# Image 1's q, k and values made ahead of the first maxima, and image 0's low parts made by VectorE

**Profiler page.** How to read it: one execution, slowest core, us unless ns; L and a number is a source line. 1 busy time by engine, 2 the same in 40 slices (tenths; PEclk the granted TensorE clock), 3 DMA queues, 4 the chain that set the end, 5 groups by cost and what they waited for, 6 DMA issues and landing times.

```text
span 1734.7 us, 33327 instructions
## 1 busy us (share of the span) xinstructions
PE 1680.9 (97%) x12402; PEld 677.8 (39%) x12402; DVE 1456.1 (84%) x2414; ACT 1368.5 (79%) x2480; POOL 337.7 (19%) x411
## 2 busy tenths in 40 slices
PE   4999999999999999999999999999999997699999
PEld 2333333333333333333333333333333332355555
DVE  4899999999999999999999999999999991455552
ACT  1288888888888888888888888888888887566664
POOL 4101111111111111111111112121211011322220
PEclk8599999999999999999999999999999998799999
DMA  6133333333333333333333333333333301233332
GB/s 118 24 45 57 56 59 56 59 56 59 54 60 54 60 55 60 55 60 53 61 53 62 53 62 52 50 52 51 51 50 53 51 18 48 87 99 107 105 109 73
DMA packets 58817, 106.17 MB, mean 61 GB/s; under 512 B 33184, under 2 KB 33952, under 8 KB 58656
## 3 DMA queue, kind: packets, MB, share of 16 engines
q1 hardware_dynamic: 56352, 95.66, 32.3%
q10 hardware_dynamic: 2304, 8.39, 1.2%
HBM read 34.48 MB, written 9.06 MB: 25 GB/s over the span
## 4 chain that ended last, share of the span: by engine, by line
PE 91%; DVE 4%; DMA 1%; SPq 1%; POOL 1%; issue 1%; ACT 1%; DVEq 0%; ACTq 0%; POOLq 0%
PE psum L619 30%; PE psum L590 26%; PE psum L603 12%; PE psum L685 6%; PE psum L528 4%; DVE maxes L877 4%; PE psum L657 2%; PE psum L658 2%; PE psum L659 2%; PE psum L565 2%; PE psum L520 2%; PE psum L702 1%; DMA k_stack<-k_low 0%; POOL rms_out L500 0%; PE psum L540 0%
## 5 line engine op out<-in xcount | busy, mean ns | idle before, releaser
L877 DVE TENSOR_REDUCE maxes<-psum 128x1 f32<-128x512 f32 x2048 | 1277.4, 683 | 107.7 <-PE psum L590 105.6
L794 ACT ACTIVATE probs<-psum 128x512 f32<-128x512 f32 x2048 | 1109.3, 597 | 194.0 <-PE psum L603 168.9
L590 PE MATMUL psum<-k_stack,q_stack 62*128 62x512 f32 x2048 | 772.3, 458 | 8.3 <-DMA k_stack<-k_low 4.7
L603 PE MATMUL psum<-q_stack,k_stack 64*128 64x512 f32 x2048 | 752.9, 451 | 1.0 <-ACT probs L794 0.9
L619 PE MATMUL psum<-probs,values 128*32 128x256 f32 (+1 forms) x6912 | 620.2, 431 | 0.5 <-ACT probs L794 0.5
L590 PEld LDWEIGHTS psum<-k_stack,q_stack 62*128 62x128 f32 x2048 | 317.2, 188 | 523.6 <-DVE maxes L877 434.8
L603 PEld LDWEIGHTS psum<-q_stack,k_stack 64*128 64x128 f32 x2048 | 305.0, 185 | 14.3 <-ACT probs L794 9.0
L619 PEld LDWEIGHTS psum<-probs,values 128*32 128x32 f32 x6912 | 136.1, 108 | 310.6 <-issue 231.1
L417 POOL CAST parts<-neg_max 128x16 fp32r<-128x16 f32 x64 | 12.7, 198 | 534.9 <-DVE neg_max L856 534.9
L685 PE MATMUL psum<-probs,inv_den 128*128 128x512 f32 x256 | 116.5, 598 | 0.0
L803 ACT ACTIVATE probs<-psum,params_sb 128x512 f32<-128x512 f32 x128 | 82.2, 686 | 20.9 <-PE psum L659 14.8
(11 more groups left out here) (82 smaller groups left out, 998.2 us busy)
## 6 DMA issues: line engine op xcount, KB each, us to landing
q_stack<-q_high SPq DMA_DIRECT2D x128, 128.0 KB, 3.7
k_stack<-k_high SPq DMA_DIRECT2D x128, 128.0 KB, 5.2
x_sb<-in_x SPq DMA_DIRECT2D x16, 512.0 KB, 7.0
q_stack<-q_low SPq DMA_DIRECT2D x64, 128.0 KB, 6.3
k_stack<-k_low SPq DMA_DIRECT2D x64, 128.0 KB, 7.0
q_stack<-rows SPq DMA_DIRECT2D x512, 2.0 KB
attn<-raw SPq DMA_DIRECT2D x128, 64.0 KB, 2.3
inv_den<-inv_den_rows SPq DMA_DIRECT2D x128, 64.0 KB, 2.3
```

The source lines that it names most:

```text
L590: nc.tensor.matmul(psum[:, BANKS + tile % BANKS, :], q_stack[used, place, p, chunk % 4, chunk // 4, :], k_stack[used, place, p, HALF * key ...
L603: nc.tensor.matmul(psum[:, tile % BANKS, :], k_stack[used, place, p, 128 * chunk:128 * chunk + 128], q_stack[used, place, p, :, t, :], sta ...
L794: nc.scalar.activation(probs[:, tile % 8, :], psum[:, tile % BANKS, :], ACT.Exp, scale=SCALE).then_inc(probs_ready, 1)
L877: nc.vector.tensor_reduce(maxes[:, chunk // 4, j, 4 * p + chunk % 4, key_half:key_half + 1], psum[:, BANKS + max_tile(u, s, k) % BANKS, :] ...
```

**Starting point.**

- time, median of 3 (lowest to highest): 1737.22 us (1735.89 to 1737.3)
- profiled execution, its own time: 1736.72 us
- span of the profile: 1734.7 us
- PE busy: 1680.9 us, 97%
- DVE busy: 1456.1 us, 84%
- ACT busy: 1368.5 us, 79%
- POOL busy: 337.7 us, 19%
- PE's share of the chain that ended last: 91%
- mean granted clock of TensorE: 0.977 of full speed

**Computes.**

```python
g = group_norm(x, 32 groups) * norm_w + norm_b
qkv = einsum('oc,bcl->bol', qkv_w, g) + qkv_b        # 8 heads, 16 channels each
weight = softmax(einsum('bhct,bhcs->bhts', q*scale, k*scale), axis=-1)
h = einsum('bhts,bhcs->bhct', weight, v)
x = x + proj_w @ h + proj_b
h = gelu(rmsnorm2d(x, norm1_w));  x = x + conv_w @ h + conv_b
h = gelu(ffn_w1 @ rmsnorm2d(x, norm2_w) + ffn_b1);  out = x + ffn_w2 @ h + ffn_b2
```

**Change tried.** All four q and k products of image 0 stand in one place (b = -2, second half, step 2), followed by its two groups of values; those of image 1 stand in one place too (b = -1, second half, step 2), directly in front of the first maximum. Image 1's products go to banks 0, 1, 2 and 6 without a wait between them. For image 0, GpSimd makes only the high parts, and VectorE makes the low parts. Steps whose side job is gone split the multiplication with the values in two, as other steps without one do.

```diff
...
 SIDE_STEPS = ((1, 3, 5, 7, 9, 13), (1, 5, 9, 13))
 LAST_PROJ = (0, 15)
+FIRST_BANKS = ((0, 1, 2, 3), (0, 1, 2, 6))
+PROLOGUE = len(FIRST_BANKS)
+
 (NORM_W, NORM_B, Q_B, K_B, PROJ_B, RMS1_W, CONV_B, RMS2_W, FFN_B2, V_B, FFN_B1) = range(11)
 PARAMS = FFN_B1 + HB
...
             return {None: range(STEPS), 0: range(2), 1: range(2, 7), 2: range(7, 13), 3: range(13, STEPS)}[part]
-        def fills(b):
-
-            return is_number(b) and b == -2
-
         def qk_bank(c, n):
-
-            return psum[:, n, :] if c == 0 else misc
+            return psum[:, FIRST_BANKS[c][n], :] if c < PROLOGUE else misc
+
+        def prologue_image(b, half, s):
+
+            return b + 2 if half == 1 and s == 2 and 0 <= b + 2 < PROLOGUE else None
         weights_in, x_in = sem("weights_in"), [sem(f"x_in{n}") for n in range(EARLY_X)]
...
                 pool.wait_ge(qk_full, 4 * c + 2 * n + 2)
                 at_least(pool, stack_in, c * (2 * 16 * STACK_DMAS))
                 nc.gpsimd.tensor_copy(high[:, :], full[:, :]).then_inc(qk_high, 1)
+                if c == 0:
+                    return
                 pool.wait_ge(qk_high, 2 * c + n + 1)
                 nc.gpsimd.tensor_tensor(out=low[:, :], in0=full[:, :], in1=high[:, :].bitcast(fp32),
                                         op=ALU.subtract).then_inc(split_done, 1)
...
             def qk_product(c, n):
                 weight, t = ((wq, 0), (wq, 1), (wk, 0), (wk, 1))[n]
-                if n > 0 and c > 0:
+                if c >= PROLOGUE and n > 0:
                     pe.wait_ge(qk_full, c * 4 + n)
                 nc.tensor.matmul(qk_bank(c, n), weight[:, :], hid[:, HALF * t:HALF * t + HALF],
                                  start=True, stop=True).then_inc(qk_ready, 1)
...
             def side_jobs(b, parity, half, s):
                 c = b + 2
-                if (half, s) == LAST_K and has_image(b + 1):
+                if (half, s) == LAST_K and b + 1 >= PROLOGUE and has_image(b + 1):
                     qk_product(b + 1, 3)
                 if (half, s) == GROUP_MEAN and (has_image(c) or has_image(b + 1)):
                     at_least(pe, qk_full, images_until(b + 1) * 4)
                 if (half, s) == GROUP_MEAN and has_image(c):
+                    at_least(pe, v_full, min(b + 2, PROLOGUE) * 2)
                     pe.wait_ge(gn_stats, b + 3)
                     nc.tensor.matmul(misc[:, 0:1], group_mean[:, :], mean_var[:, 0:1],
                                      start=True, stop=True).then_inc(gn_mean, 1)
-                if (half, s) == VALUES[0] and has_image(b + 1):
+                if (half, s) == VALUES[0] and b + 1 >= PROLOGUE and has_image(b + 1):
                     if has_image(c):
                         pe.wait_ge(mean_taken, b + 3)
                     values_of(b + 1, 0)
...
                     at_least(pe, v_full, b * 2 + 3)
                     pe.wait_ge(gn_mix, b + 3)
                     nc.tensor.matmul(misc[:, 0:1], group_mean[:, :], g_mix, start=True, stop=True).then_inc(gn_group, 1)
-                if (half, s) == VALUES[1] and has_image(b + 1):
+                if (half, s) == VALUES[1] and b + 1 >= PROLOGUE and has_image(b + 1):
                     if has_image(c):
                         pe.wait_ge(gn_var, b + 3)
                     pe.wait_ge(v_full, b * 2 + 3)
...
                             pe.wait_ge(proj_taken, b * 2 - 1)
                         nc.tensor.matmul(misc, wp[:, :], attn[:, HALF * t:HALF * t + HALF],
                                          start=True, stop=True).then_inc(proj_ready, 1)
-                if half == 1 and s in QK_STEPS and has_image(c):
+                if prologue_image(b, half, s) is not None:
+                    pe.wait_ge(hid_ready, c + 1)
+                    at_least(pe, qk_full, c * 4)
+                    for n in range(4):
+                        qk_product(c, n)
+                    at_least(pe, gn_var, c + 1)
+                    values_of(c, 0)
+                    pe.wait_ge(v_full, c * 2 + 1)
+                    values_of(c, 1)
+                if half == 1 and s in QK_STEPS and c >= PROLOGUE and has_image(c):
                     n = QK_STEPS.index(s)
                     if n == 0:
                         pe.wait_ge(hid_ready, b + 3)
...
                         at_least(pe, v_full, images_until(b + 1) * 2)
                         at_least(pe, proj_taken, images_until(b - 1) * NT)
                     qk_product(c, n)
+
+            def has_job(b, half, s):
+
+                spared = {0: (LAST_K, *VALUES), -1: ((1, QK_STEPS[0]), (1, QK_STEPS[1]), (1, QK_STEPS[2]))}.get(b, ())
+                return s in SIDE_STEPS[half] and (half, s) not in spared
             def wait_for_bank(tile, freed):
...
                 u = b * 2 + half
                 for s in steps_of(part):
-                    broken = s in SIDE_STEPS[half] or b == IMAGES and (half, s) == LAST_PROJ
+                    broken = has_job(b, half, s) or b == IMAGES and (half, s) == LAST_PROJ
                     middle = 2 if s % NK == 1 and not broken else 1
                     for k in range(4):
                         maximum_scores(u, s, k)
                         if has_unit(u):
                             scores(u, 2 * parity + half, s, k)
-                        if k == 1 and broken:
+                        if k == 1 and (broken or b < 0):
                             side_jobs(b, parity, half, s)
                         if k == middle and not broken:
                             weigh_before(u, parity, half, s, 0, QUARTER)
...
                 nc.scalar.activation(full[:, HALF * (n % 2):HALF * (n % 2) + HALF], qk_bank(c, n), ACT.Identity,
                                      bias=params[:, bias:bias + 1]).then_inc(qk_full, 1)
+            def take_values(c, part):
+                act.wait_ge(v_ready, c * 2 + (part + 1))
+                nc.scalar.copy(values[:, c % 2, 4 * part:4 * part + 4, :, 0:CH],
+                               misc.rearrange("p (k h i) -> p k h i", k=4, i=CH)).then_inc(v_full, 1)
+
             def side_jobs(b, parity, half, s):
                 u = b * 2 + half
-                if (half, s) == LAST_K and has_image(b + 1):
+                if prologue_image(b, half, s) is not None:
+                    for n in range(4):
+                        take_qk(b + 2, n)
+                    for part in range(2):
+                        take_values(b + 2, part)
+                if (half, s) == LAST_K and b + 1 >= PROLOGUE and has_image(b + 1):
                     take_qk(b + 1, 3)
                 if (half, s) == GROUP_MEAN and has_image(b + 2):
                     act.wait_ge(gn_mean, b + 3)
...
                 if (half, s) == GROUP_VAR and has_image(b + 2):
                     act.wait_ge(gn_group, b + 3)
                     nc.scalar.activation(g_var, misc[:, 0:1], ACT.Identity, bias=gn_eps).then_inc(gn_var, 1)
-                if (half, s) in VALUES and has_image(b + 1):
-                    part = VALUES.index((half, s))
-                    act.wait_ge(v_ready, b * 2 + 3 + part)
+                if (half, s) in VALUES and b + 1 >= PROLOGUE and has_image(b + 1):
                     at_least(act, pv_done, u * STEPS)
-                    nc.scalar.copy(values[:, 1 - parity, 4 * part:4 * part + 4, :, 0:CH],
-                                   misc.rearrange("p (k h i) -> p k h i", k=4, i=CH)).then_inc(v_full, 1)
+                    take_values(b + 1, VALUES.index((half, s)))
                 for t in range(NT):
                     if (half, s) == proj_step(b, t) and has_image(b - 1):
                         act.wait_ge(proj_ready, (b - 1) * NT + (t + 1))
                         nc.scalar.activation(attn[:, HALF * t:HALF * t + HALF], misc, ACT.Identity,
                                              bias=out_bias[:, :]).then_inc(proj_taken, 1)
-                if half == 1 and s in QK_STEPS and has_image(b + 2):
+                if half == 1 and s in QK_STEPS and b + 2 >= PROLOGUE and has_image(b + 2):
                     take_qk(b + 2, QK_STEPS.index(s))
             def slot(b, parity, half, part=None):
...
                 nc.vector.memset(settle, 0.0)
                 nc.vector.bn_aggr(mean_var[:, :], stats[:, :, :].rearrange("p a b -> p (a b)")).then_inc(gn_stats, 1)
+            def first_rests(n, full, high, low):
+
+                dve.wait_ge(qk_high, n + 1)
+                nc.vector.tensor_tensor(out=low[:, :], in0=full[:, :], in1=high[:, :].bitcast(fp32),
+                                        op=ALU.subtract).then_inc(split_done, 1)
+
             def side_jobs(b, parity, half, s):
                 if half == 1 and has_image(b + 3):
...
                         statistics(b + 3, s // 9)
                     if s == 13:
                         statistics_of_both(b + 3)
-                if half == 0 and fills(b) and s == 0:
+                if b == -2 and half == 1 and s == 15:
+                    first_rests(0, q_full, q_high, q_low)
```

(2 more changed lines are left out.)

**After the run.** The edit hardly moved the run time (-0.35%).

| | before | after |
|---|---|---|
| median of 7 runs each (lowest to highest) | 1737.22 us (1735.70 to 1738.67) | 1730.50 us (1729.05 to 1732.96) |
| ratio after to before, 95% interval | | 0.9965 [0.9955, 0.9975] |
| span of the profile | 1734.7 us | 1728.9 us |
| mean granted clock of TensorE | 0.977 | 0.979 |

The kernel is 0.35% faster, 6.7 us between the medians (4.3 to 7.8 by the interval).

The account below looks back on a forecast made before the run. VectorE's maxima were taken to pace the start, TensorE to bound the kernel behind it. Terms: +5.5 - 5.4 + 0.7 - 2.9 = -2.1 us, giving likeliest 1735.1 us, range 1732.0 to 1738.6.

Parts of the forecast that it names:

- The gaps: Between image 0's first maxima: three VectorE idle times of about 1.8 us, at image 1's products, removed, 5.4 us saved.
- time saved at the start reaches the end: Behind the start the kernel is bound by TensorE, so time saved early should reach the end; no separate size.
- The work in front of the first maxima: Before the first maximum: TensorE does all image 1's products and values; first maxima at about 40.3 us, 5.5 later.
- Image 1's normalised image: Before image 1's products: ready at 30.4 us instead of 31.4, GpSimd making no low parts there.
- The four products: Image 1's q and k products ahead of the first maxima: 3.78 us a pair, less overlap, 6.9 us.
- The two groups of values: Image 1's values: about 3 us ahead of the maxima, with a copy between; removed from image 0's loop, 0.93 each.
- the clock's rise behind the products: Ahead of the first maxima: products reckoned at 3.78 us a pair, value groups afterwards at 1.16 us each, not 2.08.
- The low parts made by VectorE bring nothing on this path: On the path to the first maxima: no gain, as the stacks would land long before 40 us.
- A wait for the rows of maxima: At the first scores: without gaps they come so soon after the row DMAs that 0.7 us of waiting is added.
- The work taken out of image 0's loop: In image 0's loop: fourth product and two value groups removed, together 2.9 us saved.
- The fourth product: In image 0's loop: 2.08 us at the half clock, credited 1.0, since other work then fills the stretch before the rise.

**Why the prediction was right in its direction and wrong in its size.**

**The main cause.** Three q and k products of image 1 stood between the first 52 maxima, where VectorE sets the pace (0.60 us a tile); each left VectorE idle for 1.7 to 1.8 us. With those three made ahead, and nothing else of image 1 moved, the kernel took 1731.28 us, ratio to before 0.9967 [0.9954, 0.9979]; the whole change took 1730.50, 0.9965 [0.9955, 0.9975]. With the three put back between the maxima and the rest left moved it took 1734.27, 0.9985 [0.9976, 0.9995]; the loss is not the full 5.6 us, because the first maximum then came 2.6 us sooner. With all of image 1's work put back, it took 1737.51, no gain at all. In the traces the stretch from the first maximum to the first scores (the second use of the scores, for the exponential) fell from 37.37 to 31.73 us. The products are free where they now stand, because TensorE had idled there: before, it waited 4.7 us for the last DMA into the stacks that the scores are made from. With the three products alone ahead it still waited 0.79 us.

**The gaps, forecast at -5.4 us: right.** They gave 5.64 with the whole change and 5.5 alone. The prediction also said that time saved at the start reaches the end; the trace is 6.17 us ahead by step 13 of image 0, and the whole span is 5.8 us shorter.

**The work in front of the first maxima, forecast at +5.5 us: the step that failed most.** The first maxima were forecast for 40.3 us and came at 37.86, so the change cost 3.1 us there. Two terms were mis-sized. Image 1's normalised image was forecast for 30.4 and the products on it began at 29.52: 0.9 sooner. The four products were reckoned at the half clock, 6.9 us, and took 5.5 (29.52 to 35.04, where the values begin), since the granted clock rose from 0.50 to 1.00 at about 33.5, in their midst. The two groups of values took 2.8 us (to 37.86; forecast 3). The prediction had put the clock's rise behind the products. That it came within them was not luck of one profile: in the five profiles with three or four of these products in a row ahead of the maxima, the rise came 3.2 to 4.9 us after the first of them began.

**"The low parts made by VectorE bring nothing on this path": right for the stacks, too small for GpSimd.** With image 1's work back in its old places the first maximum came at the same 19.79 us after image 0's first product, although the low parts were issued 0.6 us sooner. But GpSimd's queue also holds image 1's group statistics. The prediction counted this in its 1.0 us for the normalised image; it came 1.9 us sooner than before (31.4 to 29.5). With the low parts back on GpSimd the statistics came after them, image 1's first product came 1.42 us later, and the kernel took 1733.57 us. Whether the three products alone would bring as much with the low parts left on GpSimd was not run. An estimate from these traces: they would begin at 15.95 us after image 0's first product and take 4.7, which is 0.8 us past the stacks' arrival.

**A wait for the rows of maxima (the DMAs that bring the finished maxima to the scores), forecast at +0.7 us: none.** With the gaps gone the maxima ran on into the first scores at their pace of 0.6 us a tile, and no wait shows there.

**The work taken out of image 0's loop, forecast at -2.9 us: about right, plus a gift of the clock.** The traces show 1.91 + 0.91 + 0.80 = 3.6 us. The two groups of values account for 1.7 (forecast 1.9). The fourth product was credited with 1.0, and 1.91 was seen. That difference is the clock's: it rose 4.9 us after the first scores in the profile after, and 7.1 in the profile before. Profiles without that product in the loop took 9.14, 9.80, 10.76 and 11.05 us from the first scores to the group mean of step 3, for a rise after 4.9, 6.6, 8.8 and 9.2 us: roughly 0.4 us for each microsecond that the rise is later. At the rise of the profile before, that line gives 10.1, and the product's own price is 11.05 - 10.1, about 0.9 us, an estimate. The three other profiles with the product in the loop give 0.8 to 1.0 in the same way (10.36, 10.93 and 11.01 us for a rise after 5.7, 6.7 and 7.4). So these estimates bear out the credit of 1.0. Whether the change makes the rise come sooner, or this profile was lucky, is open; one profile of each kernel cannot tell.

**The sum.** Front 2.4 better than forecast, rows 0.7, the clock in the loop about 0.9, the gaps 0.2, and the values 0.2 worse: some 4.1 us, which is the distance from -2.1 to the -6.17 that the trace shows by step 13. The fourth product and the values, moved ahead as well, hardly count: they cost 3.1 us in front and give back 3.6 in the loop, and kernels with one or both returned to the loop took 1731.28 to 1731.95 us, not to be told apart from 1730.50.

**What to carry to other kernels.**

Put small jobs of a busy engine where that engine waits anyhow, not where it feeds another engine that sets the pace: there each product of 2.07 us cost 1.7 to 1.8 us of idle time of the other. Find how long the wait is (here some 5 us from the normalised image to the stacks' arrival). What reaches beyond it delays the start one for one: the whole change put 3.1 us there. Here the loop behind gave that back, and whether three products or everything was moved made no difference that the runs could tell (1731.28 and 1730.50 us). And when a job is moved onto the path to the start, look at every queue that now leads to it: GpSimd's low parts did not matter until image 1's statistics behind them did.

**What was not expected of the hardware.**

TensorE's clock fell from 1.00 to 0.50 in the midst of steady work: in the profile after, at about 43.8 us, after 6 us in which TensorE did one product of maxima every 0.60 us, paced by VectorE. It stayed at 0.50 until the scores had joined (74.5 us), although the modelled busy time of TensorE is 10.00 of 10 us from 44 to 54. One product of 512 columns takes 2.07 us at that clock, against 1.11 for the one that ran at 33.01 us, about where the clock rose, when the three products alone stood ahead. The busy share did not show the clock here.

The clock rose at different times for the same work. Image 0's four products, the same instructions in all eight kernels, took from 5.51 to 6.76 us; the profile's clock reads 1.00 all through them, so that only their length shows it. In the four kernels whose loop is the same up to step 3, the rise came 4.9, 6.6, 8.8 and 9.2 us after the first scores. The latest one, with the three products put back (first scores at 73.29 us):

```profile
73.00:82.00 9.00, 9.00 (x45) 3.46 (x44) 7.14 (x13) 5.63 (x10) 0.00 (x0) 0.50 0.00 0
82.00:83.00 1.00, 1.00 (x12) 0.34 (x4) 0.39 (x2) 0.19 (x1) 0.00 (x0) 0.74 0.00 0
```

At some 0.4 us for each microsecond this alone moves the time by nearly 2 us, of the order of the spread of the runs (1729.05 to 1732.96). The Trainium skill, page "TensorE: Matmul & The Clock Gate", Part 1, says that the default state is throttled, that activity releases it, and that the point of release varies from run to run. The traces agree that it varies. The Trainium skill gives the spread there as half a microsecond to either side; here, after the same first scores, the rises lie up to 4.3 us apart, in four kernels whose work before differs.

Issuing the stacks' last DMAs 0.6 us sooner brought nothing: the last transfer took 6.88 instead of 6.28 us. From 24 to 32 us the mean busy share of the DMA engines shows as 1.03 to 1.06 in both profiles, so in this stretch the DMAs, not their issue, set the arrival.
